# Loading the ffn stage's weights and making its first inputs in the tail of the mlp stage

**Profile.** One profiled execution on the slowest core, in us unless ns is written; L12 is line 12 of the kernel. 1 busy time (PEld: TensorE's weight loads), 2 busy tenths in 40 slices (PEclk: granted clock), 3 DMA queues, 4 the chain that ended last, 5 costly groups with the idle time before them and its releaser, 6 DMA issues. The chain is left out here.

```text
span 2967.2 us, 38272 instructions
## 1 busy us (share of the span) xinstructions
PE 2444.2 (82%) x14016; PEld 1562.0 (53%) x14016; DVE 1474.0 (50%) x2749; ACT 1142.5 (39%) x1867; POOL 1121.3 (38%) x735
## 2 busy tenths in 40 slices
PE   5899958888889999656766399999999890599997
PEld 4666635555444444234445277777777660245543
DVE  2455533424345555277776003444444455167775
ACT  1222214444324444235566103232332332277772
POOL 7655300000147878554453001212212125256551
PEclk9999979999979999877877699999999995699998
DMA  5334232122122120224423800221212224844534
GB/s 198 141 115 155 85 140 93 65 87 88 46 69 63 49 67 24 97 80 137 142 94 112 287 15 15 86 89 68 85 71 85 85 85 139 159 93 110 124 95 114
DMA packets 109924, 293.08 MB, mean 99 GB/s; under 512 B 13985, under 2 KB 63649, under 8 KB 86862
## 3 DMA queue, kind: packets, MB, share of 16 engines
q1 hardware_dynamic: 97582, 245.98, 23.1%
q0 software_dynamic: 12192, 45.09, 7.6%
HBM read 219.38 MB, written 92.64 MB: 105 GB/s over the span
## 5 line engine op out<-in xcount | busy, mean ns | idle before, releaser
L1727 POOL TENSOR_TENSOR e_drive<-e_od,e_coef 128x1536 f32<-128x1536 f32 x16 | 68.4, 4276 | 668.7 <-DVE e_coef L1708 668.7
L2350 DVE TENSOR_TENSOR e_mt<-e_up_ps,e_silu 128x256 f32<-128x256 f32 x128 | 53.0, 423 | 467.8 <-issue 165.2
L2235 PE MATMUL e_gate_ps<-e_y,e_wg 128*128 128x256 f32 x1024 | 249.6, 387 | 27.5 <-DMA e_wu<-in_mlp_up 15.3
L2243 PE MATMUL e_up_ps<-e_y,e_wu 128*128 128x256 f32 x1024 | 244.2, 382 | 25.2 <-DVE e_mt L2350 25.2
L2249 PE MATMUL e_out_ps<-e_wo,e_mt 128*128 128x512 f32 x512 | 263.7, 597 | 0.0
L1495 ACT ACTIVATE c_p<-c_s_ps 128x1024 f32<-128x1024 f32 (+1 forms) x160 | 150.2, 939 | 224.0 <-PE c_s_ps L1446 222.1
L2243 PEld LDWEIGHTS e_up_ps<-e_y,e_wu 128*128 128x128 f32 x1024 | 196.2, 192 | 52.8 <-DVE e_mt L2350 25.6
L2235 PEld LDWEIGHTS e_gate_ps<-e_y,e_wg 128*128 128x128 f32 x1024 | 188.5, 194 | 61.3 <-issue 26.3
L1382 POOL TENSOR_TENSOR c_total<-c_total,c_p 128x1024 f32<-128x1024 f32 x96 | 200.0, 2083 | 13.0 <-ACT c_p L1495 4.0
L2301 ACT ACTIVATE e_silu<-e_gate_ps 128x256 f32<-128x256 f32 x128 | 46.3, 383 | 362.0 <-PE e_gate_ps L2235 333.4
L376 PE MATMUL a_fw<-a_xt,a_dft 128*128 128x256 f32 x768 | 170.6, 383 | 13.5 <-ACT a_sq L447 12.8
(11 more groups left out here) (260 smaller groups left out, 5048.7 us busy)
## 6 DMA issues: line engine op xcount, KB each, us to landing
a_xf<-in_x_twice SPq DMA_DIRECT2D x16, 1024.0 KB, 6.1
a_xl<-in_x_twice SPq DMA_DIRECT2D x16, 1024.0 KB, 8.0
h<-a_xn SPq DMA_DIRECT2D x16, 1024.0 KB, 10.8
b_x<-h SPq DMA_DIRECT2D x16, 1024.0 KB, 6.8
d_hs<-h SPq DMA_DIRECT2D x16, 1024.0 KB, 6.6
hs<-d_hs SPq DMA_DIRECT2D x16, 1024.0 KB, 7.7
e_hs<-hs SPq DMA_DIRECT2D x16, 1024.0 KB, 4.9
e_res<-h SPq DMA_DIRECT2D x16, 1024.0 KB, 4.8
```

What stands on the lines that cost most here:

```text
L1727: self.nc.gpsimd.tensor_tensor(out, od, coef, ALU.mult).then_inc(self.drive_ready, 1)
L2235: last = nc.tensor.matmul(gate_ps[n % 2][:, 0:N], wg[:, c, m * P:(m + 1) * P], y[:, g % 2, c, :], start=(c == 0), stop=(c == HC - 1))
L2243: last = nc.tensor.matmul(up_ps[n % 2][:, 0:N], wu[:, c, m * P:(m + 1) * P], y[:, g % 2, HC + c, :], start=(c == 0), stop=(c == HC - 1))
```

**Starting point.**

| what | value |
|---|---|
| time, median of 3 runs | 2975.82 us (2972.36 to 2975.92) |
| the profiled execution | 2968.95 us, its span 2967.2 us |
| TensorE busy | 2444.2 us, 82% |
| VectorE busy | 1474.0 us, 50% |
| ScalarE busy | 1142.5 us, 39% |
| GpSimd busy | 1121.3 us, 38% |
| mlp stage's last normalised tile on VectorE | starts 2485.89, 1.34 us |
| first instruction of the ffn stage's queues | 2492.38 us |
| ffn gate weights issued by GpSimd | 2494.00 us |
| first copies of transposed inputs on ScalarE (two) | 2518.43 to 2520.35 us |
| TensorE busy and granted clock, 2475 to 2530 | 3.79 us, 0.50 |
| the same, 2530 to 2570 | 28.08 us, 0.74 |
| the same, 2570 to 2620 | 28.75 us, 0.76 |
| the same, 2620 to 2700 | 80.00 us, 1.00 |
| GpSimd's smoothed copy waiting for the rows of `h2` | 2 times, 56.8 us, the longest 50.2 us |

**Reference program.**

```python
x = _layernorm(x + _L0_attn_ref(x), axis=-1)
x = _layernorm(x + _L0_xattn_ref(x, ...), axis=-1)    # ends with an mlp and a state write
x = _layernorm(x + _L0_ffn_ref(x, ...), axis=-1)

# the end of the second block: H = 512, M = 2048
gate = jnp.einsum('bli,oi->blo', g_in, mlp_in_w[0])
up = jnp.einsum('bli,oi->blo', u_in, mlp_in_w[1])
mlp_out = jax.nn.silu(gate) * up
hidden_states = rat_write(hidden_states, mlp_out, ...)   # hs * A_full + out * B_full

# the third block: features 2048, I = 1024, weights hold whole numbers of -127 to 127
def _dynamic_quant(x, inv_smooth):
    xs = x.astype(jnp.float32) * inv_smooth
    scale = jnp.maximum(jnp.max(jnp.abs(xs), axis=-1, keepdims=True) / QMAX, 1e-08)
    q = jnp.clip(jnp.round(xs / scale), -QMAX, QMAX)
    return (q, scale)
def _quant_gemm(q, x_scale, w_q, w_scale):
    acc = q @ w_q.T
    return acc * x_scale * w_scale[None, :]
x_flat = x.reshape(-1, H).astype(jnp.bfloat16)
qg, sg = _dynamic_quant(x_flat, inv_gate)
qu, su = _dynamic_quant(x_flat, inv_up)
gate_out = _quant_gemm(qg, sg, w_gate, s_wgate)
up_out = _quant_gemm(qu, su, w_up, s_wup)
inter = jax.nn.silu(gate_out) * up_out
inter = jnp.clip(inter, -SWIGLU_LIMIT, SWIGLU_LIMIT).astype(jnp.bfloat16)
qi, si = _dynamic_quant(inter, inv_inter)
out = _quant_gemm(qi, si, w_down, s_wdown)
```

**Change tried.** A new class, `FfnStart`, allocates five buffers that both stages use. The mlp stage takes its weights `wg`, `wu`, `wo`, its input `y` and its product `mt` as views of them. The ffn weights, its smoothing factors, the first two tiles' rows in bfloat16 and the first tile's two smoothed copies go into the same buffers as soon as the mlp stage's last reader of each is done. The ffn stage begins with them; a barrier alone stands between the two stages, and their semaphores are cleared together at the end. The mlp stage's GpSimd program now waits for the last gate and up products between its tiles 13 and 14, and makes the two smoothed copies ahead of tile 15's drive.

```diff
@@ -2105,7 +2105,35 @@
-def pass_mlp(nc, sem, y2_t, w_gate, w_up, w_out, du, du_bias, ab_bias, hs1, h1, h2):
+class FfnStart:
+    def __init__(self, nc, ctx, sem):
+        def sb(name, shape, dt):
+            return ctx.enter_context(nc.sbuf_tensor("ef_" + name, shape, dt))
+        self.w_in_up = [sb("wg", [P, D // P, FF], BF16), sb("wu", [P, D // P, FF], BF16)]
+        self.wd_xb = sb("wd_xb", [P, FF // P + 2, D], BF16)
+        self.inv = sb("inv", [P, 2, D], F32)
+        self.xs = sb("xs", [P, 2, D], F32)
+        self.w_in = [sem(f"ef_w_{name}_in") for name in ("gate", "up", "down")]
+        self.inv_in = [sem(f"ef_inv_in{i}") for i in range(2)]
+        self.xb_in = [sem(f"ef_xb_in{r}") for r in range(2)]
+        self.xs_ready = sem("ef_xs_ready")
+    def mlp_views(self):
+        wg, wu = (w[:].rearrange("p k f -> p (k f)").bitcast(F32).rearrange("p (c m) -> p c m", m=M)
+                  for w in self.w_in_up)
+        wo = self.wd_xb[:].rearrange("p k d -> p (k d)").bitcast(F32)[:, 0:M // P * OD]
+        y = self.inv[:].rearrange("p i d -> p (i d)").rearrange("p (i c t) -> p i c t", i=2, c=2 * HC)
+        mt = self.xs[:].rearrange("p i d -> p (i d)").rearrange("p (m t) -> p m t", m=M // P)
+        return wg, wu, wo.rearrange("p (m o) -> p m o", o=OD), y, mt
+def pass_mlp(nc, sem, y2_t, w_gate, w_up, w_out, du, du_bias, ab_bias, hs1, h1, h2, nxt, ffn_w, ffn_inv):
@@ -2125,12 +2153,8 @@
             return ctx.enter_context(nc.psum_tensor("e_" + name, shape, dt))
         ident = sb("ident", [P, P])
-        wg = sb("wg", [P, HC, M])
-        wu = sb("wu", [P, HC, M])
-        wo = sb("wo", [P, MC, OD])
-        y = sb("y", [P, 2, 2 * HC, N])
+        wg, wu, wo, y, mt = nxt.mlp_views()
         silu = sb("silu", [P, 2, N])
-        mt = sb("mt", [P, MC, N])
         hs = sb("hs", [P, 2, D])
         res = sb("res", [P, 2, D])
         stats = sb("stats", [P, 4, 6])
@@ -2207,6 +2231,10 @@
                     load_y(t // GT + 2)
                 if t + 2 < TILES:
                     load_state(t + 2)
+                if t == TILES - 2:
+                    for i in range(2):
+                        sp.wait_ge(up_ready, SLOTS)
+                        sp.dma_start(nxt.inv[:, i, :], ffn_inv[i]).then_inc(nxt.inv_in[i], 16)
                 store_tile(t)
                 if t + 2 < TILES:
                     load_residual(t + 2)
@@ -2216,9 +2244,32 @@
         @block.gpsimd
         def _(pool):
             identity(nc, pool, ident[:], ident_zero, ident_ready)
-            for t in range(TILES):
+            def drive(t):
                 pool.wait_ge(hs_in[t % 2], t // 2 * 16 + 16)
                 w.pool_drive(pool, t, t % GT, 0, hs[:, t % 2, :])
+            for t in range(TILES - GT):
+                drive(t)
+            pool.wait_ge(gate_ready, SLOTS)
+            nc.gpsimd.dma_start(nxt.w_in_up[0][:], ffn_w[0].rearrange("(c p) f -> p c f", p=P)) \
+                .then_inc(nxt.w_in[0], 16)
+            pool.wait_ge(up_ready, SLOTS)
+            nc.gpsimd.dma_start(nxt.w_in_up[1][:], ffn_w[1].rearrange("(c p) f -> p c f", p=P)) \
+                .then_inc(nxt.w_in[1], 16)
+            drive(TILES - 2)
+            pool.wait_ge(last_out, 2)
+            for t in range(2):
+                pool.wait_ge(h2_out[t], 16)
+                nc.gpsimd.dma_start(nxt.wd_xb[:, FF // P + t, :], h2[t * P:(t + 1) * P, :]).then_inc(nxt.xb_in[t], 16)
+            nc.gpsimd.dma_start(nxt.wd_xb[:, 0:FF // P, :], ffn_w[2].rearrange("(c p) d -> p c d", p=P)) \
+                .then_inc(nxt.w_in[2], 16)
+            for i in range(2):
+                pool.wait_ge(nxt.xb_in[0], 16)
+                pool.wait_ge(nxt.inv_in[i], 16)
+                nc.gpsimd.tensor_tensor(nxt.xs[:, i, :], nxt.wd_xb[:, FF // P, :], nxt.inv[:, i, :], ALU.mult) \
+                    .then_inc(nxt.xs_ready, 1)
+            drive(TILES - 1)
         @block.tensor
         def _(pe):
@@ -2435,7 +2486,7 @@
-def pass_ffn(nc, sem, h2, w_gate, w_up, w_down, inv_gate, inv_up, inv_inter, s_gate, s_up, s_down, out):
+def pass_ffn(nc, sem, h2, inv_inter, s_gate, s_up, s_down, out, begun):
     KD, KF = D // P, FF // P
@@ -2450,14 +2501,11 @@
             return ctx.enter_context(nc.psum_tensor("f_" + name, shape, dt))
         ident = sb("ident", [P, P], BF16)
-        w_in_up = [sb("wg", [P, KD, FF], BF16), sb("wu", [P, KD, FF], BF16)]
-        wd = sb("wd", [P, KF, D], BF16)
-        inv = sb("inv", [P, 2, D])
+        w_in_up, wd, inv, xs = begun.w_in_up, begun.wd_xb[:, 0:KF, :], begun.inv, begun.xs
         inv_i = sb("inv_i", [P, FF])
         ws = sb("ws", [P, 2, FF])
         ws_d = sb("ws_d", [P, D])
-        xb = sb("xb", [P, 2, D], BF16)
-        xs = sb("xs", [P, 2, D])
+        xb = begun.wd_xb[:, KF:KF + 2, :]
         q = sb("q", [P, 2, D], BF16)
         qt = sb("qt", [P, 2, KD, P], BF16)
         amax = sb("amax", [P, 3])
@@ -2477,12 +2525,10 @@
         gu_ps = [ps(f"gu_ps{i}", [P, FF]) for i in range(2)]
         down_ps = [ps(f"down_ps{i}", [P, 512]) for i in range(2)]
-        w_in = [sem(f"f_w_{name}_in") for name in ("gate", "up", "down")]
-        inv_in, consts_in = [sem(f"f_inv_in{i}") for i in range(2)], sem("f_consts_in")
+        w_in, consts_in = begun.w_in, sem("f_consts_in")
         ident_zero, ident_ready = sem("f_ident_zero"), sem("f_ident_ready")
-        xb_in = [sem(f"f_xb_in{r}") for r in range(2)]
+        xb_in, xs_ready = begun.xb_in, begun.xs_ready
         last_in = sem("f_last_in")
-        xs_ready = sem("f_xs_ready")
         scale_steps, rscale_ready = sem("f_scale_steps"), sem("f_rscale_ready")
         shifted, q_ready = sem("f_shifted"), sem("f_q_ready")
         turned, copied = sem("f_turned"), sem("f_copied")
@@ -2518,8 +2564,6 @@
         @block.sync
         def _(sp):
-            sp.dma_start(inv[:, 0, :], inv_gate).then_inc(inv_in[0], 16)
-            sp.dma_start(inv[:, 1, :], inv_up).then_inc(inv_in[1], 16)
             for dst, src in ((ws[:, 0, :], s_gate), (ws[:, 1, :], s_up), (inv_i[:], inv_inter), (ws_d[:], s_down)):
                 sp.dma_start(dst, src).then_inc(consts_in, 16)
@@ -2548,8 +2592,6 @@
             def smooth(t, i):
                 if is_tile(t):
                     pool.wait_ge(xb_in[t % 2], t // 2 * 16 + 16)
-                    if t == 0:
-                        pool.wait_ge(inv_in[i], 16)
                     wait(pool, q_ready, 2 * t - 1 + i)
                     nc.gpsimd.tensor_tensor(xs[:, i, :], xb[:, t % 2, :], inv[:, i, :], ALU.mult).then_inc(xs_ready, 1)
@@ -2571,14 +2613,7 @@
                     nc.gpsimd.dma_start(res[:, t % 2, :], h2[t * P:(t + 1) * P, :], accum_op=ALU.add) \
                         .then_inc(added[t % 2], 16)
-            load(0)
-            load(1)
-            nc.gpsimd.dma_start(w_in_up[0][:], w_gate.rearrange("(c p) f -> p c f", p=P)).then_inc(w_in[0], 16)
             identity(nc, pool, ident[:], ident_zero, ident_ready)
-            smooth(0, 0)
-            nc.gpsimd.dma_start(w_in_up[1][:], w_up.rearrange("(c p) f -> p c f", p=P)).then_inc(w_in[1], 16)
-            smooth(0, 1)
-            nc.gpsimd.dma_start(wd[:], w_down.rearrange("(c p) d -> p c d", p=P)).then_inc(w_in[2], 16)
             load(2)
             for t in range(-1, TILES + 2):
                 add_residual(t - 2)
@@ -2853,15 +2888,14 @@
             pass_write_read(nc, sem, attn_t, h1, ins["attn_out"], ins["attn_du"], ins["attn_du_bias"],
                             ins["attn_ab_bias"], ins["mlp_read"], ins["mlp_gain"], ins["mlp_shift"], hs1, y2_t)
     h2 = dram("h2", (TOK, D))
-    if "e" in passes:
-        with semaphores(nc) as sem:
-            pass_mlp(nc, sem, y2_t, ins["mlp_gate"], ins["mlp_up"], ins["mlp_out"], ins["mlp_du"],
-                     ins["mlp_du_bias"], ins["mlp_ab_bias"], hs1, h1, h2)
-    if "f" in passes:
-        with semaphores(nc) as sem:
-            pass_ffn(nc, sem, h2, ins["ffn_gate"], ins["ffn_up"], ins["ffn_down"], ins["ffn_inv_gate"],
-                     ins["ffn_inv_up"], ins["ffn_inv_inter"], ins["ffn_s_gate"], ins["ffn_s_up"],
-                     ins["ffn_s_down"], out)
+    with semaphores(nc) as sem, ExitStack() as ctx:
+        ffn_start = FfnStart(nc, ctx, sem)
+        pass_mlp(nc, sem, y2_t, ins["mlp_gate"], ins["mlp_up"], ins["mlp_out"], ins["mlp_du"],
+                 ins["mlp_du_bias"], ins["mlp_ab_bias"], hs1, h1, h2, ffn_start,
+                 (ins["ffn_gate"], ins["ffn_up"], ins["ffn_down"]), (ins["ffn_inv_gate"], ins["ffn_inv_up"]))
+        nc.all_engine_barrier()
+        pass_ffn(nc, sem, h2, ins["ffn_inv_inter"], ins["ffn_s_gate"], ins["ffn_s_up"], ins["ffn_s_down"], out,
+                 ffn_start)
 def lay_out(inputs):
```

**Forecast.** TensorE was taken to bound the ffn stage once it runs, with the stage's start as what the change acts on. 57 us saved, less 5 for the drive and 2 for stores, gave about 50 net: 2926 us, range 2914 to 2943.

**After the run.** The kernel now needs 1.3% less time.

The changed kernel takes 2929.51 us (median of 4 runs, 2928.68 to 2937.37); the kernel before, run beside it, 2974.09 us. The ratio is 0.9867, 95% interval 0.9855 to 0.9879: about 1.3% less time. The profiled execution took 2930.31 us, its span is 2928.5 us, against 2967.2 us before.

What follows compares the result with a forecast made beforehand.

Steps and rivals of the forecast that it cites:

- The gain inside the ffn stage: Start of the ffn stage: with weights already loaded, tile 2 starts at about 2557 in place of 2614.5, 57 us saved.
- The first gate product: Start of the ffn stage: its inputs are in place at about 2506.5 in place of 2520.4.
- Tile 0's products: TensorE, ffn stage: 10 + 10 us at the low clock, with about 3 us of transposes besides.
- Tile 1's round: TensorE, ffn stage: one round of 23 us before tile 2 starts, plus some 4 us of filling.
- The cost in the mlp tail: End of the mlp stage: 5 us lost to the late last drive and 2 us to the stores.
- the held drive: GpSimd, last mlp tile: two multiplies (8.2 us) ahead of the drive end the stage 3, perhaps 8 us later; 5 taken.
- the arrival of the source rows: DMA queue, mlp tail: rows asked for at about 2454 arrive at 2463, after the 9 us they took before.
- The term for the stores: mlp tail: stores share the DMA with the down weights, costing 2 us.
- the way to a slower kernel: Rows queue behind 8 MB of weights, landing only at 2515; stage ends 50 us later, about 2980 us; slower 0.02.
- 14 us for copies: Ffn start: with the first smoothed copies made early, VectorE's maximum can start at about 2492.5 instead of 2506.6, 14 us earlier.

**Why the prediction was right, and where it was not.**

**The outcome and its main cause.** The forecast was 2926 us, in 2914 to 2943, and faster with a chance of 0.96; the time is 2929.5 us, against 2974.1 before. The cause of the gain is the early load of the ffn weights. With the weights early and the source rows and copies left where they had been, the kernel took 2930.4 us; with rows and copies early and the weights left, 2969.0 us against 2971.7 of the kernel before beside it, ratio 0.9993 [0.9983, 1.0002]. Before, TensorE's up product of tile 0 waited for its weights until 2551.6, and tile 2 had no rows until all three weights were in; its gate product began at 2614.5. After, no product waits for a weight, and that gate product begins at 2577.4.

**The gain inside the ffn stage: right in size.** The forecast had tile 2's gate product 57 to 58 us nearer to the stage's start. Measured were 60.2 us: 62.0 us from the start in place of 122.2. The first gate product came 13.3 us after the start, where 14 had been forecast. Tile 0's products took 8.62 and 7.07 us where 10 and 10 had been taken, as TensorE's granted clock was 0.98 of full speed from 2530 to 2570, against 0.74 before, when it had stood idle for 10.0 us between them. Tile 1's round took 30.6 us (2546.75 to 2577.35) where 23 and 4 of filling had been taken; that the two errors nearly cancel is luck.

**The cost in the mlp tail: mis-sized.** It was put at 5 us for the held drive and 2 for the stores, and 19.2 us were lost. The step that failed is the arrival of the source rows 9 us after they were asked for, at 2463; they took 26.3 us and came at 2483.9. The 9 us was from a queue with nothing ahead, and here 8 MB of weights had been issued ahead, half of which had still to land: with the rows put ahead of the up weights, and only the gate weights before them, they took 5.9 us, and the drive was 7.7 us late, within the 3 to 8 us that the prediction had. The term for the stores measured nothing: from VectorE's last step to the start of the ffn stage it took 4.7 us (5.2 before), as the down weights' traffic had ended at 2505.6, before the last store was issued. The weights also left later than the free memory allowed: the last up product ended at 2413.4, but GpSimd issued the gate weights at 2421.5, after tile 13's drive, where its program has them. By the Trainium skill, "DMA: Bandwidth & Descriptors", section "Queues, rings and completion order", a DMA engine goes round between the queues that have work, packet by packet. The trace agrees: the last store but two, on SyncE's queue, took 9.6 us beside the weights (issued at 2430.47, the load that waits for it at 2440.02) and 3.9 us before, while the rows, on the weights' own queue, waited for all that stood ahead. The prediction named this as the way to a slower kernel, and priced it only for rows landing at 2515; the likeliest case had too little of it.

**The sum.** 60.2 less 19.2 is 41.0 us, where the forecast had 57 less 7, so 50. The measured ratio, 0.9867 [0.9855, 0.9879], is 36 to 43 us. The time is in the range because its upper side left 17 us for such a miss, not because the cost was foreseen.

**What the copies were worth: nothing beside early down weights.** The prediction counted 14 us for copies that are ready when the stage starts. They do give 12.9 us there (first gate product 13.3 us after the start, 26.2 us without them). But the stage starts 13.0 us later with them than without, so the terms cancel. A kernel without early copies doesn't win those 19 us back, since there is a second hold of which the prediction knew nothing. With that hold gone too, in the kernel of 2912.0 us below, the first gate product came 13.7 us after the start of the stage, so there the copies seem to give their 12 us; that is an estimate from the two distances, as no run had the down weights late and no early copies.

**The second hold.** GpSimd ends its stage with a drain, and the drain ended only when the transfers that GpSimd had issued were in. With the last drive ahead of the copies, VectorE was done at 2489.0, yet the ffn stage started at 2508.0: the drain ran to 2507.4, 0.8 us after the DMA traffic of the down weights ended (2506.6). The last store, slowed by the same traffic, was in at 2498.5. That kernel took 2925.1 us. With the down weights also moved into the ffn stage it took 2912.0 us, ratio 0.9796 [0.9780, 0.9813], and the stage started 5.0 us after VectorE's last step. Moving the down weights alone gave 2931.3 us, no gain, as the held drive then decides. So 17.5 us more, by the medians, lay behind two waits that hide each other.

**What to carry to other kernels.**

When loads are started early on a queue, look at what stands behind them on the same queue and on the same engine: a small load that the critical chain needs, put behind weights of which 4 MB had still to land, took 26 us for 6, and an engine that waits for it holds its next step of the chain too. Issue early only what the next stage needs at its start; a transfer of GpSimd still under way at a stage's end holds the barrier through its drain, even when nobody needs its data yet. When taking one wait away brings less than the trace promised, look for a second one that ends nearly as late before giving the first up, and try both together.

**What the runs showed of the hardware that had not been expected.**

- GpSimd's drain at a stage's end lasts until its transfers are in: in the four kernels with the down weights under way it ended at 2507.4 with traffic until 2506.6, at 2501.8 with traffic until 2501.2, at 2511.4 with traffic until 2510.6, and at 2506.3 with traffic until 2505.6. With none of its own transfers under way it ended within 0.5 us of its last operation, as at 2493.4 with the copy until 2493.0, at 2501.3 with the operation until 2500.9, and at 2476.7 with the operation until 2476.6 in the kernel before. Whether another engine's transfers hold it too, no run shows.
- GpSimd's copies and VectorE's steps stop each other. With the rows ahead of the up weights, GpSimd made its copies, from bfloat16 to float32 with two inputs in on-chip memory, beside VectorE's chain. A step of 48 elements on VectorE took 4.07 us in place of 0.18 and ended at 2469.3, as the first copy did. That copy took 5.73 us in place of 4.07: it had begun at 2463.55, while VectorE added two tensors until 2465.3. With the copies early and the weights not it was the same: 4.06 us for the step, 6.12 for the longer copy. By the Trainium skill, "SBUF — State Buffer", section "SBUF: two separate sides", GpSimd and some of VectorE's operations share a pair of ports that whoever starts first keeps for its whole instruction; these times agree, as each side went on within 0.1 us of the other's end.
